# Products of ones at the start of TensorE, and a new call order for three engines, in a recommendation tower

### What is the reference?

```python
e = stack([tbl_f[ids[:, f]] for f in range(26)], axis=1)          # 512 x 26 x 64
x = layer_norm(dense_t @ Wd.T, gd, bd)                            # 512 x 128
y = layer_norm(einsum('bnd,ed->bne', e, Ws), gs, bs)
y = layer_norm(einsum('bne,pn->bep', y, Wsi), gsi, bsi)           # 512 x 128 x 32
T = concatenate([x[:, None, :], swapaxes(y, 1, 2)], axis=1)       # 512 x 33 x 128
Z = einsum('bnd,bmd->bnm', T, T)                                  # lower triangle, 528 values
z = layer_norm(Zflat @ Wl.T, gl, bl) * (arange(512) < 384)
h = maximum(concatenate([z, dense_t], axis=1) @ W_top1 + b_top1, 0)
h = maximum(h @ W_top2 + b_top2, 0)
return h @ W_top3                                                 # 512 x 1
```

### Which lines change?

A new function `warm_up` is called eight times at the start of TensorE's order; each call multiplies a tile of ones by itself four times into a bank of PSUM that later work overwrites. The order of the calls on TensorE, ScalarE and VectorE is rewritten from the first call almost to the last; what each call does, and the gathers on GpSimd, stay as they were. `folded_weights` now precedes `transposes(0)`; `project(0)` is called after `spread_products(2)` where it was called after `transposes(4)`; on VectorE `fold_weights` moves forward and `bias_parts` back. The diff, cut to the new function, the beginnings of the three orders and one later piece:

```diff
+            def warm_up(k):
+
+                if k == 0:
+                    pe.wait_ge(consts_ready, 2)
+                for _ in range(4):
+                    pe.matmul(PF[:, 0:P], ones[:, :], ones[:, :], start=True, stop=True)
...
+            warm_up(0)
+            warm_up(1)
+            warm_up(2)
             bias_sums()
+            warm_up(3)
+            warm_up(4)
             spread_matrix()
+            warm_up(5)
+            warm_up(6)
+            warm_up(7)
+            folded_weights()
             transposes(0)
-            folded_weights()
             dense_layer(0)
             spread_products(0)
+            transposes(1)
             dense_layer(1)
-            transposes(1)
+            spread_products(1)
+            dense_layer(2)
             transposes(2)
-            dense_layer(2)
-            spread_products(1)
-            spread_products(2)
-            dense_layer(3)
-            transposes(3)
             combine(0)
             combine(1)
-            x_projected()
             combine(2)
             combine(3)
+            spread_products(2)
+            project(0)
+            transposes(3)
             combine(4)
+            combine(5)
             spread_products(3)
-            combine(5)
+            x_projected()
...
+            transposes(17)
+            spread_products(17)
+            gram_products(8, 0)
+            gram_products(8, 1)
+            mlp2(0)
...
             spread_matrix()
+            wl5_copy()
             embT_copy(0)
-            wl5_copy()
             scale_wl(0)
             scale_wl(1)
             dense_copy(0)
+            embT_copy(1)
             scale_wl(2)
+            dense_copy(1)
             u_spread(0)
...
             centre_wsi()
-            centre_ws()
-            gamma_weights()
             place(0)
             place(1)
             place(2)
             place(3)
+            centre_ws()
+            fold_weights()
+            gamma_weights()
             place(4)
             place(5)
             place(6)
             place(7)
-            fold_weights()
-            bias_parts()
             place(8)
             place(9)
             place(10)
             place(11)
             place(12)
+            bias_parts()
             centre_wd()
```

More of the change, by code:

```diff
@@ L645, in _ @@
             gram_products(0, 0)
+            transposes(6)
+            gram_products(0, 1)
+            spread_products(6)
+            gram_products(1, 0)
             transposes(7)
-            gram_products(0, 1)
-            spread_products(7)
-            project(2)
+            gram_products(1, 1)
             combine(12)
             combine(13)
+            spread_products(7)
+            project(3)
+            gram_products(2, 0)
             transposes(8)
-            gram_products(1, 0)
             combine(14)
@@ L662, in _ @@
             spread_products(9)
[L663 to L666, removed]
             project(4)
             combine(18)
-            gram_products(3, 0)
             combine(19)
+            gram_products(3, 1)
+            transposes(10)
+            spread_products(10)
             transposes(11)
             combine(20)
-            gram_products(3, 1)
+            combine(21)
+            project(5)
             spread_products(11)
-            combine(21)
+            gram_products(4, 0)
@@ L676, in _ @@
             transposes(12)
-            project(5)
+            gram_products(4, 1)
+            spread_products(12)
+            gram_products(5, 0)
+            transposes(13)
             combine(22)
             combine(23)
[L680 to L683, removed]
             spread_products(13)
             project(6)
-            transposes(14)
             combine(24)
             combine(25)
-            gram_products(5, 0)
@@ L690, in _ @@
-            spread_products(14)
+            flat_layer(0, 0)
+            flat_layer(0, 1)
+            flat_layer(0, 2)
             combine(26)
             combine(27)
+            flat_layer(0, 3)
+            project(7)
+            flat_layer(0, 4)
             gram_products(5, 1)
[L694 to L699, removed]
-            gram_products(6, 0)
+            transposes(14)
@@ L701, in _ @@
+            transposes(15)
+            gram_products(6, 0)
+            spread_products(14)
+            spread_products(15)
+            gram_products(6, 1)
+            gram_products(7, 0)
+            z_transposes(0)
+            transposes(16)
+            gram_products(7, 1)
+            mlp1(0, 0)
             combine(28)
             combine(29)
[L703 to L713, removed]
             combine(30)
             combine(31)
+            project(8)
+            spread_products(16)
+            mlp1(0, 1)
+            mlp1(0, 2)
+            mlp1(0, 3)
+            transposes(17)
[3 more added lines that the diff above has]
+            mlp2(0)
             combine(32)
@@ L733, in _ @@
+            flat_layer(1, 1)
             project(10)
+            flat_layer(1, 2)
             gram_products(9, 0)
-            transposes(20)
+            flat_layer(1, 3)
+            flat_layer(1, 4)
             combine(36)
             combine(37)
+            gram_products(9, 1)
+            transposes(20)
+            transposes(21)
+            gram_products(10, 0)
             combine(38)
@@ L740, in _ @@
             spread_products(20)
-            gram_products(9, 1)
-            transposes(21)
+            z_transposes(1)
             project(11)
-            gram_products(10, 0)
             spread_products(21)
[L746 to L750, removed]
+            gram_products(10, 1)
+            mlp1(1, 0)
+            mlp1(1, 1)
+            mlp1(1, 2)
             combine(40)
-            gram_products(10, 1)
             combine(41)
+            gram_products(11, 0)
+            mlp1(1, 3)
+            gram_products(11, 1)
             transposes(22)
@@ L757, in _ @@
             combine(43)
-            gram_products(11, 0)
-            z_transposes(1)
             spread_products(22)
             project(12)
[L762 to L766, removed]
             spread_products(23)
-            transposes(24)
+            mlp2(1)
             combine(44)
             combine(45)
-            gram_products(12, 0)
+            transposes(24)
+            mlp3(1)
             spread_products(24)
@@ L963, in _ @@
             dense_copy(0)
+            embT_copy(1)
             scale_wl(2)
+            dense_copy(1)
             u_spread(0)
-            dense_copy(1)
-            embT_copy(1)
+            scale_wl(3)
+            u_spread(1)
+            dense_copy(2)
             embT_copy(2)
[L969 to L972, removed]
+            c_copy(0)
+            u_spread(2)
+            y_square(0)
             embT_copy(3)
-            u_spread(2)
+            y_spread(0)
@@ L991, in _ @@
             x_sums_copy(0)
             x_sums_copy(1)
-            y_spread(1)
+            u_spread(5)
+            dense_copy(3)
+            y_square(2)
             gram_copy(0, 0)
+            embT_copy(6)
+            y_spread(2)
+            gram_copy(0, 1)
+            gram_copy(1, 0)
             u_spread(6)
             embT_copy(7)
-            gram_copy(0, 1)
+            gram_copy(1, 1)
+            c_copy(3)
             u_spread(7)
-            y_square(2)
-            c_copy(3)
+            y_square(3)
@@ L1001, in _ @@
+            gram_copy(2, 0)
             embT_copy(8)
-            y_spread(2)
-            gram_copy(1, 0)
-            gram_copy(1, 1)
+            y_spread(3)
+            gram_copy(2, 1)
+            gram_copy(3, 0)
             u_spread(8)
             embT_copy(9)
-            y_square(3)
             c_copy(4)
-            gram_copy(2, 0)
-            y_spread(3)
             u_spread(9)
+            y_square(4)
+            c_copy(5)
+            gram_copy(3, 1)
+            y_spread(4)
@@ L1012, in _ @@
             embT_copy(10)
-            gram_copy(2, 1)
+            x_columns(1)
             u_spread(10)
-            y_square(4)
-            gram_copy(3, 0)
-            c_copy(5)
             embT_copy(11)
-            y_spread(4)
-            gram_copy(3, 1)
-            x_columns(1)
+            y_square(5)
+            gram_copy(4, 0)
+            embT_copy(12)
+            y_spread(5)
+            gram_copy(4, 1)
             u_spread(11)
-            embT_copy(12)
-            y_square(5)
+            gram_copy(5, 0)
@@ L1025, in _ @@
+            embT_copy(13)
             c_copy(6)
-            gram_copy(4, 0)
-            y_spread(5)
             u_spread(12)
-            embT_copy(13)
-            gram_copy(4, 1)
             y_square(6)
             u_spread(13)
-            embT_copy(14)
[L1034 to L1039, removed]
+            c_copy(7)
+            y_spread(6)
+            y_square(7)
+            x_sums_copy(2)
@@ L1040, in _ @@
+            gram_copy(5, 1)
+            embT_copy(14)
+            embT_copy(15)
```

(98 more changed lines are left out.)

139 lines of the change are left out of this document (57 added, 82 removed).

### What did one profiled run look like?

The page is one execution under the profiler, slowest core; times in us unless marked ns, Lnnn a source line. Parts: engine busy times, 40 slices in busy tenths (PEclk is TensorE's granted clock), DMA queues, the critical chain, the costliest instruction groups (busy, mean ns, idle before and its releaser), DMA issues.

```text
span 226.6 us, 3315 instructions
## 1 busy us (share of the span) xinstructions
PE 163.1 (72%) x1189; PEld 111.9 (49%) x1189; DVE 120.7 (53%) x325; ACT 79.8 (35%) x221; POOL 107.2 (47%) x139
## 2 busy tenths in 40 slices
PE   0349883097679489619899079729968999988975
PEld 0113473063536466415456077506536777567564
DVE  2892250086646366544973086407736698775510
ACT  2100550324424425232355025026123654445152
POOL 4777377466665665746507561731736000622000
PEclk9999999659679659976999959976995899999999
DMA  6781011111111110321101111310100021000000
GB/s 229 292 334 29 17 20 30 23 19 29 19 22 21 23 22 18 65 71 24 23 4 23 23 22 27 78 38 0 32 18 18 15 51 39 1 0 3 0 0 0
DMA packets 8817, 9.76 MB, mean 43 GB/s; under 512 B 2881, under 2 KB 6209, under 8 KB 8674
## 3 DMA queue, kind: packets, MB, share of 16 engines
q0 software_dynamic: 3328, 3.41, 7.7%
q1 hardware_dynamic: 5186, 5.18, 6.9%
q10 hardware_dynamic: 288, 0.97, 1.2%
HBM read 7.98 MB, written 0.00 MB: 35 GB/s over the span
## 4 chain that ended last, share of the span: by engine, by line
PE 46%; another core or an unknown queue 22%; DVE 12%; ACT 8%; issue 5%; DMA 4%; POOL 2%; ACTq 0%; POOLq 0%
PE pz L483 7%; PE pc L443 6%; PE py L466 6%; PE tu L426 5%; PE pf L498 3%; PE py L604 3%; DMA emb<-tables_dram,rows_at 2%; PE pf L528 2%; PE py L461 2%; DVE u_sum L1234 2%; DVE y_ms L1251 2%; DVE prod L1231 2%; PE py L498 2%; PE tu L416 2%
## 5 line engine op out<-in xcount | busy, mean ns | idle before, releaser
L381 POOL DMA_INDIRECT emb<-tables_dram,rows_at x104 | 99.2, 954 | 72.0 <-PE tu L416 29.5
L1231 DVE TENSOR_TENSOR prod<-tu,emb 128x256 f32<-128x256 f32 x26 | 11.0, 422 | 53.0 <-remote 35.2
L443 PE MATMUL pc<-wbd,emb 128*128 128x192 f32 (+4 forms) x128 | 29.0, 361 | 12.6 <-DVE emb L1245 11.9
L483 PE MATMUL pz<-T 128*64 128x67 f32 x512 | 25.8, 246 | 14.7 <-ACT gram L864 11.5
L483 PEld LDWEIGHTS pz<-T 128*64 128x64 f32 x512 | 20.6, 152 | 25.7 <-issue 24.2
L443 PEld LDWEIGHTS pc<-wbd,emb 128*128 128x128 f32 x128 | 22.1, 229 | 19.5 <-DVE emb L1245 13.6
L864 ACT ACTIVATE gram<-pz 128x268 f32<-128x268 f32 x32 | 12.5, 392 | 41.3 <-remote 25.7
L1251 DVE TENSOR_REDUCE y_ms<-ysq 128x16 f32<-128x512 f32 x32 | 20.4, 679 | 11.6 <-ACT ysq L853 6.1
L426 PE MATMUL tu<-mbd,embT 128*128 128x128 f32 x104 | 20.1, 328 | 5.6 <-ACT embT L838 4.3
L853 ACT ACTIVATE ysq<-py 128x512 f32<-128x512 f32 x32 | 17.3, 594 | 15.1 <-PE py L466 8.9
L426 PEld LDWEIGHTS tu<-mbd,embT 128*128 128x128 f32 x104 | 16.5, 223 | 10.7 <-ACT embT L838 7.4
(11 more groups left out here) (145 smaller groups left out, 201.4 us busy)
## 6 DMA issues: line engine op xcount, KB each, us to landing
emb<-tables_dram,rows_at POOLq DMA_INDIRECT x104
z<-gram SPq DMA_DIRECT2D x48, 32.0 KB
wl<-wl_dram SPq DMA_DIRECT2D x1, 1024.0 KB
w<-w_flat_dram SPq DMA_DIRECT2D x1, 768.0 KB
dense_w<-dense_w_dram ACTq DMA_DIRECT2D x1, 640.0 KB
w<-w_dense_dram SPq DMA_DIRECT2D x1, 512.0 KB
w<-w_dram SPq DMA_DIRECT2D x1, 512.0 KB
small_w<-small_w_dram SPq DMA_DIRECT2D x1, 383.0 KB
```

What stands on the lines that cost most here:

```text
L381: pool.indirect_dma_start(emb[:, 2 * pair + half, :], None, t["tables"], bass.IndirectOffsetOnAxis(ap=rows_at[:, 2 * g + half, j:j + 1], a ...
L443: mm = pe.matmul(PC[m % NPC][:, :, :].rearrange("p b c -> p (b c)")[:, col:col + n], of, wbd[:, :, :].rearrange("p b c -> p (b c)")[:, at: ...
L483: mm = pe.matmul(PZ[2 * PR * h:2 * PR * h + 2 * PR, ITEMS * b:ITEMS * (b + 1)], of[:, 0:2 * PR], of, start=True, stop=True)
L1231: dve.tensor_tensor(prod[:, i % 2, :], TU[i % NTU][:, QUAD:2 * QUAD], emb[:, 4 * i:4 * i + 4, :].rearrange("p t d -> p (t d)"), ALU.mult). ...
```

### How fast was the old version?

| quantity | value |
|---|---|
| median of 3 runs | 228.15 us (226.48 to 229.82) |
| the profiled execution: its own time | 228.46 us |
| the profiled execution: its span | 226.6 us |
| mean granted TensorE clock | 0.88 |
| TensorE busy, x1189 products | 163.1 us (72%) |
| VectorE busy | 120.7 us (53%) |
| GpSimd busy | 107.2 us (47%) |
| ScalarE busy | 79.8 us (35%) |

### Did it help?

New time over old: 1.0164, so slower.

| quantity | before | after |
|---|---|---|
| median of 22 runs each | 228.23 us (225.94 to 230.71) | 232.95 us (229.13 to 235.78) |
| the profiled execution: its own time | 228.46 us | 236.65 us |
| the profiled execution: its span | 226.6 us | 234.8 us |
| mean granted TensorE clock | 0.880 | 0.847 |
| VectorE, ScalarE, GpSimd busy | 120.7, 79.8, 107.2 us | 120.4, 80.0, 107.4 us |

The change made the kernel slower: 1.0164 times the time before, 95% interval 1.0124 to 1.0203; whether the loss is under or over 2% is not settled. The profiled execution of after, 236.65 us, lies above all of its timed runs, 3.7 us over their median, so what its profile shows of the loss is on the large side.

A forecast was written before the change was run, and what follows sets the result against it. It took TensorE, not at its best rate, to bound the kernel where the change acts first. Savings of 2.5, about 3 and about 9 us made 14.5 us, later effects cancelling: 213.5 us, 8 times in 10 between 201 and 227.

The forecast's parts named there:

- The folded weights at the full rate: Early on TensorE: the eight 128x512 passes would take 3.43 us instead of 5.95, saving 2.5 us.
- Their earlier start: At the kernel's start: not waiting for the first transposes lets the folded weights start about 3 us earlier.
- About 9 us of a 12.42 us wait with no named source: Early waits of VectorE and ScalarE: about 9 us go, through a smaller backlog and an earlier call of the first projection.
- a backlog at a low clock: Reading of the early 12.42 us wait: TensorE's products end later than their records say, not a transfer.
- Later waits may take back ... I let these cancel: After the start: later waits may take back some of 14.5 us or the denser order add to it; net zero assumed.
- The strongest way to be wrong: Through the middle: TensorE waits out each ScalarE copy at a low clock; front gain lost, some 8 us added, 236 us.
- The rival, gathers released later: Raised with the experiments, no chance given: order harmless, but each quad's gathers wait for transposes three quads before, so release later.

### Why was the prediction wrong?

**The main cause.** The new call order itself costs time: with the products of ones alone the kernel took 228.28 us against 226.99 before, with the new order alone 235.95. With gathers the whole change took 228.23 to 232.95 us (ratio 1.0164, 1.0124 to 1.0203); with plain loads in their place 170.35 became 178.92, 5.0% more; with the gathers unpaced 289.37 became 305.43, 5.5% more. The largest part found, with plain loads, is that the new order puts the consumer of a product too soon behind it. Between the spread products of a quad (four tiles of gathered rows) and the combining products that need its scaled rows, VectorE, ScalarE and VectorE again take 2.03 us or more, and TensorE has 2.0 us of other work or less in six quads, where the order before had so little in two. There TensorE's waits for scaled rows rose from 2.7 to 8.9 us, and in one of 2.41 us the clock fell to 1.2 GHz for 6.8 us. With that dependence cut in both orders they lay 2.1 us apart instead of 8.6. This is a balance: in the cut kernels too the new order falls from 10.4 us ahead of the old one at the projection of the first block of 32 samples to 3.2 behind at the last. Between 5 and 6 us of that are work that it only put off, and some 8 us have no tested cause.

In the kernel with gathers, that the order costs is measured; which dependence in it is not. TensorE's wait for scaled rows did not grow there (11.9 us before, 10.3 after), but that count decides little: 7.31 of the 11.9 us are one wait behind a report of TensorE that came late, its semaphore rising 7.6 us after the record's end. VectorE's wait for squares grew from 6.1 to 17.3 us, but where the dependence was cut this wait stayed long while most of the loss went. Time at half clock grew from 54 to 72 us.

**The folded weights at the full rate: right.** The prediction took 5.95 - 3.43 = 2.5 us off; in the timelines they took 6.16 us before and 3.60 after, a saving of 2.56.

**Their earlier start: right in size.** About 3 us were forecast; they began at 12.45 instead of 15.29 us.

**About 9 us of a 12.42 us wait with no named source: right at that place by luck, for the wrong reason.** The first projection began 9.9 us sooner, at 34.9 instead of 44.8 us. But such waits did not go: ScalarE's 12.2 us ahead of the folded weights' copy and VectorE's 9.9 us ahead of the mean square took its place. The projection was sooner because it is called sooner, with between 5 and 6 us of other products put behind it; with plain loads, where no such wait exists, it was 10.1 us sooner too. (It is called ahead of two quads' transposes and one quad's spread products, not "three quads earlier" as the prediction has it.) And the wait was read as products that still run, a backlog at a low clock. In the trace of before the transposes end at 36.2 us, their semaphore rises at 45.6, and the clock falls only at 40.9, after TensorE had idled. The trace speaks for a late report, not a late product: with the gathers replaced by plain loads no unnamed wait is left in the chain, the clock reads 2.4 GHz from its first entry on, and the time is 170.35 us against 226.99 on the same chip. The Trainium skill, "Perfetto Trace Analysis", section "Per-instruction lifecycle: what the profiler-reported window actually captures", says that TensorE's reported end is an estimate and that the update of a semaphore lies outside the reported window; the trace agrees, with up to 9.9 us between the two while gathers run, and with 0.01 to 0.03 us where plain loads stand in their place. It names no cause for so long a gap. What in the gathers delays the report was not separated: the plain loads changed the issuing engine, the addresses and the pace together. The Trainium skill, "DMA: Bandwidth & Descriptors", section "SWDGE vs HWDGE vs iDMA", says that a core of GpSimd computes the descriptors of its transfers in software and hardware makes those of SyncE; the two kinds are what was compared here, 226.99 against 170.35 us, but no run shows that this difference is the cause.

**"Later waits may take back ... I let these cancel": the step that failed.** The three gains were summed to 14.5 us as if the start were on the path to the end. It isn't: of 9.9 us at the first block nothing was left by the fourth (its projection began at 73.1 against 72.0 us). With the products of ones alone the folded weights took 3.60 us too, and the kernel took 228.28 us against 226.99. After that the order of the following two hundred microseconds decides, and it was given the value zero, with no lead between a product and its reader worked out for any quad. With plain loads, where the order can be read undisturbed, it went from 10.1 us ahead at the first block to 9.2 behind at the last.

**The strongest way to be wrong was the one that came.** The prediction named readers right behind products, a TensorE that waits them out and a low clock in the middle, at 236 us; the time was 232.95. In its chances, slower had 0.09 in all. What it had wrong, as far as plain loads show it, is which reader: less ScalarE's copy alone than the round trip over VectorE, ScalarE and VectorE.

**The rival, gathers released later: no.** GpSimd's waits for transposes did grow, from 29.5 to 49.1 us. But the orders differ by 8.6 us without gathers and by 16.1 us with gathers that wait for nothing, so the loss does not need it. Whether it adds something where the gathers are paced was not measured apart.

### What carries over to other kernels?

On engines that work in written order, count for each product how long its readers take, here 2.03 us or more over two engines, and keep that much work of other tiles between it and the product that needs the result. A gain at the start counts only if a later milestone moves with it, so compare several milestones, not the first, and take off what each order has only put behind the milestone. Where gathers delay TensorE's reports, compare two orders also with plain loads in their place: the distance was 2% with the gathers and 5% without, and only there could one cause be cut out and measured.

### What did the runs show of the hardware that was not expected?

- TensorE's completion reports come late while GpSimd's indirect gathers are under way: up to 9.9 us after the recorded end with gathers paced three quads ahead, up to 71.9 us with all issued at once, 0.03 us at most with plain loads. All 104 gathers at once made the kernel 1.27 times as long; plain loads in their place made it 0.75 times as long.
- The clock column reads 1.00 from the start although TensorE is at half rate there: the first 24 records of the products of ones took 5.49 us and 24 later ones 2.84 us. The first entry of the clock in the trace stands at 6.75 us, after those first records (1.04 to 6.53 us), so the column says nothing of what is ahead of it. In the trace of before it stands at 20.44 us, near the end of the folded weights (15.29 to 21.45).
